# A two-layer CIN in fp32: first loads in smaller parts, chunk 1's layer 0 by tiles into layer 2's bank, other split counts in the last chunk, another order at the end

### Which function is being tuned?

```python
def _cin(x, Ws, bs):                      # x: 512 samples, 32 fields, 32 columns, float32
    B, F, D = x.shape
    h = x
    directs = []
    for i, (W, b) in enumerate(zip(Ws, bs)):          # W0 128x(32*32), W1 128x(64*32), W2 1x(64*32)
        O, H = W.shape[0], h.shape[1]
        z = jnp.einsum('bhd,bmd,ohm->bod', h, x, W.reshape(O, H, F))
        z = jax.nn.relu(z + b[None, :, None])
        if i < n_layers - 1:
            h, direct = (z[:, :O // 2, :], z[:, O // 2:, :])
        else:
            direct = z
        directs.append(direct)
    return jnp.sum(jnp.concatenate(directs, axis=1), axis=-1)     # 512 x 129
```

### Which lines change?

x's tiles are stored in the order X4, four rotated tiles, STACK. Chunk 0's load is three parts, chunk 1's two, and W0's loads are tile 0 and the rest; their order is that of use. Chunk 1's layer 0 is multiplied tile by tile from SBUF and accumulated in `u`, which grows to a whole bank, so that `spare` and `fields4` are free then. POOL makes the remainders of W1 half by half, just ahead of the first granule that uses them. Granule 2 of chunk 0 has two split tiles, granules 1 and 3 of the last chunk have three. At the end `h2` is made in two parts, the transposes stand ahead of the final column, DVE makes `z2` and copies the column, and ACT copies the transposed half.

```diff
-X4, STACK, NEAR = 0, 1, 2
-NEAR_TILES = NEAR + GROUP
+X4, NEAR, STACK = 0, 1, 1 + GROUP
+NEAR_TILES = STACK + 1
...
-OPENING_SPLIT = ((0, 0, 0, 2, 2), (3, 2, 2, 2, 3))
+OPENING_SPLIT = ((0, 0, 2, 2, 2), (3, 2, 2, 2, 3))
+CLOSING_SPLIT = (0, 3, 3, 3, 3)          # used for i == last, where SPLIT = (3, 2, 3, 2, 3) was
...
-        u = psum("u", [P, BLOCKS * FIELDS])
+        u = psum("u", [P, CHUNK])
... sync
-            sp.dma_start(w0a[:, :, :], w0_straight).then_inc(w0_loaded, 16)
-            sp.dma_start(w0b[:, :, :], w0_mirrored).then_inc(w0_loaded, 16)
-            sp.dma_start(xn[:, 0, 0:NEAR + 1, :] ...).then_inc(opening_loaded, 16)
-            sp.dma_start(xn[:, 0, NEAR + 1:, :] ...).then_inc(xn_loaded[0], 16)
+            load_near_part(0, 0, NEAR + 1, opening_loaded[0])
+            load_w0(0, slice(0, 1))
+            load_w0(1, slice(1, T0))
+            load_near_part(0, NEAR + 1, NEAR + 3, opening_loaded[1])
+            load_near_part(0, NEAR + 3, NEAR_TILES, xn_loaded[0])
             sp.dma_start(b0s[:, :], b0).then_inc(b0_loaded, 16)
-            load_near(1)
+            load_near_part(1, 0, NEAR + 1, opening_loaded[2])
+            load_near_part(1, NEAR + 1, NEAR_TILES, xn_loaded[1])
             load_w1(0)
... tensor
-                    layer0(0, spare)
-                    pe.wait_ge(stack_prod_ready, 2)
-                    whole_stack(spare)
+                    opening(1, u)             # four fp32 tiles and the stack, each as it is ready
...
-                    if i == 0 and j == 3:
-                        pe.wait_ge(w_lo_ready, 4)
+                    if i == 0 and j in (2, 3):
+                        pe.wait_ge(w_lo_ready, j + 1)
...
             layer2(pairs - 1)                 # waits for h2's second part at its middle
+            turn(1, pairs + 2)
             pe.wait_ge(z2_ready, 1)
             pe.matmul(fields4[:, 0:4], z2[:, :], pick_bs[:, :], ...).then_inc(z2_final, 1)
-            turn(1, pairs + 2)
... vector
-            opening()                         # chunk 0; chunk 1 by layer0 below, for i == 0
+            sum_w0(0, slice(0, 1))
+            opening(0)                        # adds up the rest of W0 after its first tile
...
+            opening(1)
             for i in range(chunks):
-                if i < last:
+                if 0 < i < last:
                     layer0(number(i, 0), i + 1)
-                if i == 0:
-                    dve.wait_ge(granule_done, 1)
-                    dve.tensor_tensor(first_stack[:, :], xn[0:FIELDS, 1, STACK, :], fields4[0:FIELDS, :], ...)
-                elif i < last:
-                    if i == 1:
-                        dve.wait_ge(h1_ready, 6 * 2)
-                        dve.wait_ge(direct0_ready, 2)
                     dve.tensor_tensor(spare[rows, :], xn[rows, (i + 1) % XN_RING, STACK, :], fields4[rows, :], ...)
...
             use_u(pairs - 1)
-            dve.wait_ge(turned, 2)
-            dve.tensor_copy(res[:, :, HALF:P], acc1[:, 4 * HALF:8 * HALF]...)
+            dve.wait_ge(z2_summed, pairs)
+            dve.tensor_scalar(z2[:, :], z2_in[:, :], b2s[:, :], 0.0, ALU.add, ALU.max)
+            dve.wait_ge(z2_final, 1)
+            dve.tensor_copy(res[:, :, P:P + 1], fields4[:, 0:4]...)
... gpsimd: the subtraction of W1's half j - 2 stands ahead of granule j of chunk 0, j in (2, 3)
... scalar
-            copy_fields(1)
...
-                    if i == 1:
-                        leave_direct0(i)
                     make_stack_hi(i)
-                if i != 1:
-                    leave_direct0(i)
+                leave_direct0(i)
...
-            leave_hidden1(last, acc0)
-            act.activation(z2[:, :], z2_in[:, :], ACT.Relu, bias=b2s[:, :]).then_inc(z2_ready, 1)
-            act.activation(res[:, :, P:P + 1], fields4[:, 0:4]...)
+            leave_hidden1(last, acc0, 2)      # two activations of 256 columns
+            act.wait_ge(turned, 2)
+            act.activation(res[:, :, HALF:P], acc1[:, 4 * HALF:8 * HALF]...)
```

More of the change, by code:

```diff
@@ L45 @@
 U_AFTER = 3
-def split(i, j):
-    return OPENING_SPLIT[i][j] if i < len(OPENING_SPLIT) else SPLIT[j]
 def dve_split(i, j):
@@ L69, in number, with split @@
         return granule(i, j) - (i == last)
+    def split(i, j):
+        if i < len(OPENING_SPLIT):
+            return OPENING_SPLIT[i][j]
+        return CLOSING_SPLIT[j] if i == last else SPLIT[j]
     def splits_to(i, j):
@@ L125, in cin_kernel @@
         spare = psum("spare", [P, CHUNK])
-        u = psum("u", [P, BLOCKS * FIELDS])
+        u = psum("u", [P, CHUNK])
         h1 = psum("h1", [P, 2, CHUNK])
         prod_d = psum("prod_d", [P, DVE_TILES, CHUNK])
-        w0_loaded = sem("w0_loaded")
+        w0_loaded = [sem(f"w0_loaded{part}") for part in range(2)]
         w1_loaded = [sem(f"w1_loaded{half}") for half in range(2)]
@@ L134, in cin_kernel @@
         final_loaded = sem("final_loaded")
-        opening_loaded = sem("opening_loaded")
+        opening_loaded = [sem(f"opening_loaded{part}") for part in range(3)]
         opening_ready = sem("opening_ready")
@@ L193, in load_w1, with load_near_part, load_w0 @@
                 sp.dma_start(w1s[:, some, :], w1[:, some, :]).then_inc(w1_loaded[half], 16)
-            sp.dma_start(w0a[:, :, :], w0_straight).then_inc(w0_loaded, 16)
-            sp.dma_start(w0b[:, :, :], w0_mirrored).then_inc(w0_loaded, 16)
[L198 to L201, removed]
+            def load_near_part(i, first, stop, loaded):
+                sp.dma_start(xn[:, i, first:stop, :].rearrange("p t c -> p (t c)"),
+                             x_near[i * P:(i + 1) * P, first * CHUNK:stop * CHUNK]).then_inc(loaded, 16)
+            def load_w0(part, some):
+                sp.dma_start(w0a[:, some, :], w0_straight[:, some, :]).then_inc(w0_loaded[part], 16)
+                sp.dma_start(w0b[:, some, :], w0_mirrored[:, some, :]).then_inc(w0_loaded[part], 16)
+            load_near_part(0, 0, NEAR + 1, opening_loaded[0])
[3 more added lines that the diff above has]
+            load_near_part(0, NEAR + 3, NEAR_TILES, xn_loaded[0])
             sp.dma_start(b0s[:, :], b0).then_inc(b0_loaded, 16)
-            load_near(1)
+            load_near_part(1, 0, NEAR + 1, opening_loaded[2])
+            load_near_part(1, NEAR + 1, NEAR_TILES, xn_loaded[1])
             load_w1(0)
@@ L272, in layer1, with opening @@
                          (j == 1, j == GRANULES - 1)).then_inc(granule_done, 1)
-            def whole_stack(acc):
+            def opening(i, acc):
+                for t in range(GROUP):
+                    if i == 0 and t < 2:
+                        pe.wait_ge(w0_summed, t + 1)
+                    if t < GROUP - 1:
+                        pe.wait_ge(opening_ready, (GROUP - 1) * i + t + 1)
+                    else:
+                        pe.wait_ge(prod_ready, i + 1)
+                    pe.matmul(acc[:, :], w0a[:, t, :], prod[:, i, t, :], start=t == 0, stop=False)
+                pe.wait_ge(stack_prod_ready, i + 1)
                 pe.matmul(acc[:, :], w0a[0:FIELDS, GROUP, :], first_stack[:, :], start=False,
@@ L281, in layer2 @@
                 for a in range(BLOCKS // 2):
+                    if p == pairs - 1 and a == BLOCKS // 4:
+                        pe.wait_ge(h2_ready, chunks + 1)
                     mm = pe.matmul(u[:, 2 * a * FIELDS:2 * (a + 1) * FIELDS], h2[:, a * P:(a + 1) * P], w2s[:, :],
@@ L293, in turn @@
                 mm.then_inc(turned, 1)
[L295 to L303, removed]
+            opening(0, acc0)
             for i in range(chunks):
                 if i == 0:
-                    layer0(0, spare)
-                    pe.wait_ge(stack_prod_ready, 2)
-                    whole_stack(spare)
+                    opening(1, u)
                 elif i < last:
@@ L375, in layer0, with sum_w0, opening @@
                 dve.wait_ge(xn_loaded[i % XN_RING], near_loads(i))
[L376 to L381, removed]
-                for t in range(GROUP):
-                    if t == 1:
-                        dve.wait_ge(xn_loaded[0], 16)
-                    dve.tensor_tensor(prod[:, 0, t, :], xn[:, 0, NEAR + t, :], xn[:, 0, X4, :],
-                                      ALU.mult).then_inc(opening_ready if t < GROUP - 1 else prod_ready, 1)
+                dve.wait_ge(fields4_ready, i - 1)
+                multiply(n, xn[:, i % XN_RING, NEAR:NEAR + GROUP, :], fields4[:, :])
+            def sum_w0(part, some):
+                dve.wait_ge(w0_loaded[part], 32)
+                dve.tensor_tensor(w0a[:, some, :], w0a[:, some, :], w0b[:, some, :], ALU.add).then_inc(w0_summed, 1)
+            def opening(i):
+                for t in range(GROUP):
+                    if t == 0:
+                        dve.wait_ge(opening_loaded[2 * i], 16)
+                    elif i == 0 and t < GROUP - 1:
+                        dve.wait_ge(opening_loaded[1], 16)
+                    else:
+                        dve.wait_ge(xn_loaded[i], 16)
```

(68 more changed lines are left out.)

### What did one profiled run look like?

One profiled execution on the slowest core, in us unless ns is written; L12 is line 12 of the kernel. 1 busy time (PEld: TensorE's weight loads), 2 busy tenths in 40 slices (PEclk: granted clock), 3 DMA queues, 4 the chain that ended last, 5 costly groups with the idle time before them and its releaser, 6 DMA issues.

```text
span 531.0 us, 5421 instructions
## 1 busy us (share of the span) xinstructions
PE 509.7 (96%) x1886; PEld 345.9 (65%) x1886; DVE 457.9 (86%) x341; ACT 444.4 (84%) x542; POOL 474.5 (89%) x163
## 2 busy tenths in 40 slices
PE   2898999999999999999999999999999999999995
PEld 1255666766667766676777667676766767676674
DVE  2869899898999899898999989899998989999752
ACT  1667999899898989989898998989899898998940
POOL 0366999999999999999999999999999999999880
PEclk9899999999999999999999999999999999999999
DMA  8954534255553435554243555424454542442000
GB/s 307 361 199 195 194 122 183 114 204 197 207 197 114 159 136 207 199 207 188 103 159 155 209 199 207 172 99 160 175 207 197 198 163 101 168 183 90 0 1 20
DMA packets 13275, 88.40 MB, mean 166 GB/s; under 512 B 2113, under 2 KB 4289, under 8 KB 5185
## 3 DMA queue, kind: packets, MB, share of 16 engines
q1 hardware_dynamic: 13248, 88.06, 43.0%
HBM read 87.79 MB, written 0.26 MB: 166 GB/s over the span
## 4 chain that ended last, share of the span: by engine, by line
PE 88%; ACT 3%; DVE 2%; DMA 2%; issue 2%; POOL 0%; SPq 0%; DVEq 0%
PE acc L241 29%; PE acc L259 17%; PE acc L247 17%; PE acc L246 17%; PE u L282 3%; DMA xn<-in_x_near 2%; DVE prod L358 2%; PE acc L255 1%; PE acc L252 1%; PE acc L251 1%; PE acc L320 1%; ACT hi L496 1%; ACT h L521 1%; POOL lo L486 0%; ACT h L535 0%
## 5 line engine op out<-in xcount | busy, mean ns | idle before, releaser
L486 POOL TENSOR_TENSOR lo<-prod,hi 128x1536 fp32r<-128x1536 f32 (+1 forms) x156 | 468.6, 3054 | 21.2 <-ACT hi L496 21.1
L496 ACT ACTIVATE hi<-prod 128x1536 fp32r<-128x1536 f32 (+1 forms) x156 | 200.7, 1304 | 39.2 <-DVE prod L358 36.8
L246 PE MATMUL acc<-hi,w_hi 128*128 128x512 f32 x403 | 221.2, 549 | 0.0
L241 PE MATMUL acc<-prod,w1s 128*128 128x512 f32 x336 | 165.9, 595 | 2.6 <-issue 1.5
L358 DVE TENSOR_TENSOR prod<-xf,h 128x2048 f32<-128x2048 f32 x64 | 146.3, 2285 | 24.4 <-PE acc L259 22.6
L247 PE MATMUL acc<-hi,w_lo 128*128 128x512 f32 x403 | 158.7, 394 | 0.0
L358 DVE TENSOR_TENSOR prod<-xn,h 128x2048 f32<-128x2048 f32 x64 | 129.6, 2026 | 7.3 <-PE acc L259 4.1
L259 PE MATMUL acc<-lo,w_hi 128*128 128x512 f32 x403 | 119.3, 395 | 0.6 <-POOL lo L486 0.6
L246 PEld LDWEIGHTS acc<-hi,w_hi 128*128 128x128 f32 x403 | 76.0, 189 | 48.1 <-issue 36.9
L247 PEld LDWEIGHTS acc<-hi,w_lo 128*128 128x128 f32 x403 | 76.0, 189 | 48.0 <-issue 37.3
L259 PEld LDWEIGHTS acc<-lo,w_hi 128*128 128x128 f32 x403 | 76.1, 189 | 19.4 <-POOL lo L486 1.1
(11 more groups left out here) (52 smaller groups left out, 271.1 us busy)
## 6 DMA issues: line engine op xcount, KB each, us to landing
xn<-in_x_near SPq DMA_DIRECT2D x31, 1536.0 KB, 6.2
xf<-in_x_far SPq DMA_DIRECT2D x32, 1024.0 KB, 6.3
xt<-in_x_cols SPq DMA_DIRECT2D x16, 128.0 KB, 5.7
xn<-in_x_near SPq DMA_DIRECT2D x2, 768.0 KB, 8.2
w1s<-in_w SPq DMA_DIRECT2D x2, 512.0 KB, 13.9
w0a<-in_w_straight SPq DMA_DIRECT2D x1, 320.0 KB, 3.0
w0b_res<-in_w_mirrored SPq DMA_DIRECT2D x1, 320.0 KB, 3.3
out<-w0b_res SPq DMA_DIRECT2D x1, 258.0 KB, 2.5
```

Of the source, the lines that this page charges most:

```text
L241: mm = pe.matmul(acc[:, :], w[t], prod[:, place, t, :], start=closes[0] and t == parts, stop=closes[1] and not parts and t == GROUP - 1)
L246: pe.matmul(acc[:, :], w_hi[t], hi[:, place, t, :], start=False, stop=False)
L486: pool.tensor_tensor(lo[:, place, some, :], prod[:, place, some, :], hi[:, place, some, :].bitcast(F32), ALU.subtract).then_inc(lo_ready, 1)
L496: act.activation(hi[:, n % RING, some, :], prod[:, n % RING, some, :], ACT.Copy).then_inc(hi_ready, 1)
```

### What were the times without the change?

| what | value |
|---|---|
| time, median of 3 runs | 533.04 us (531.02 to 533.04) |
| the profiled execution | 533.04 us; its span 531.0 us |
| PE busy | 509.7 us, 96% of the span |
| POOL busy | 474.5 us, 89% |
| DVE busy | 457.9 us, 86% |
| ACT busy | 444.4 us, 84% |
| chain that ended last | PE 88%, ACT 3%, DVE 2%, DMA 2%, issue 2% |

### What happened to the run time?

Change in run time: -1.4%.

The kernel takes 525.35 us (median of 4 runs, 525.03 to 525.72) against 533.04 us before (531.02 to 533.66, 4 runs): a ratio of 0.9862, 95% interval 0.9835 to 0.989, or 7.7 us. The profiled execution took 525.03 us, its span is 523.1 us, 7.9 us shorter than the one before.

A forecast was written before the change was run, and what follows sets the result against it. TensorE was taken to pace the kernel from about 43 us on, leaving gains only in the opening and tail. The sum was 533.0 - 4.7 - 1.3 = 527.0 us, between 524.0 and 530.5.

The forecast's parts named there:

- 4.7 us at the opening: Opening: chunk 1's layer 1 starts on TensorE 4.7 us earlier, near 38.7 instead of 43.38.
- 1.3 us at the end: Tail: about 0.9 us from transposes and DVE's copy leaving the chain, about 0.4 us from halving the relu.
- the largest term: Opening: with `u` as the bank, DVE's 5.14 us wait until ACT has read `spare` goes.
- the 5.14 us and 1 us: Opening, DVE: 5.14 us of wait gone, about 1 us from the dropped `fields4` copy and finer waits; 6 us.
- what is taken back: Opening: chunk 1's relus staying on ACT and W1's remainders between POOL's first two granules cost 1 to 2 us.
- I let its data land at 15.8 as before: Opening: bytes ahead of chunk 1's last tile are the same, so its data land at 15.8 us, unchanged.
- The middle: From about 43 us on: paced by TensorE, left alone by the change, so no gain counted there.
- 0.9 forecast: Tail: transposes (0.69) and DVE's copy (0.42) leave the chain, against a far smaller copy: about 0.9 us.
- Halving the relu: Tail: halving the 0.68 us relu lets layer 2 start early, worth about 0.4 us.
- The added split tiles: The added split tiles were counted as nothing.
- The way to the other side: Opening: smaller loads land some 6 us later, TensorE at low clock, tail's gain eaten: about 533.5 us; no separate chance.

The follow-up runs named there:

- the first case: First trace of the unchanged kernel before: part of chunk 1's layer 0 ran at a lower clock; that kernel's median was 533.04 us.
- In the second: Second trace of the unchanged kernel before, with a low clock on TensorE between 40 and 46 us: 531.57 us in one run.

### Why was the prediction right?

The prediction was 527.0 us, between 524.0 and 530.5, and faster; 525.35 us was measured. Its sum was 4.7 us at the opening and 1.3 us at the end.

**The main cause: one PSUM bank.** Chunk 1's first-layer result used to lie in the bank that holds the next chunk's stacked product, so DVE stood 5.14 us until ScalarE had read it. With only that result moved to layer 2's bank, the kernel before went from 532.77 to 527.28 us (5.5 us); with only that put back, the changed kernel went from 525.35 to 530.53 us (5.2 us). The prediction named this wait as the largest term, and both directions bear it out: about 5.4 of the 7.7 us.

**How DVE's time reaches TensorE.** The prediction took the 5.14 us and 1 us as 6 us on DVE, less 1 to 2 us for the relus that stay on ScalarE and for W1's remainders. DVE's stacked product came 6.68 us earlier and layer 1 of chunk 1 on TensorE 5.38 us earlier, at 38.00 us against a forecast of 38.7. The difference, 1.3 us, is the size forecast for what is taken back, and the trace after has one new wait of that size: TensorE stands 1.34 us before 28.53, where its code waits for the second half of W1's remainders, which POOL makes from 26.04 to 28.43.

That the two traces agree so well with the forecast is in part luck. In the trace before TensorE worked without a gap from 25.24 to 41.88 us, and from such a late start the wait costs it only 2.7 us (34.16 us from there to the second matmul of a stacked product, against 31.47 with the bank alone moved); in a second trace of the same kernel, with a start at 20.77, it costs 6.2. The 5.2 and 5.5 us of the runs lie between. The 5.38 us came because layer 1 of chunk 0 also started on TensorE at 20.00 instead of 25.24, which the prediction didn't count. Nor does that early start pay by itself: with the bank alone put back it came at 20.06, and DVE's wait then cost TensorE 6.7 us, in gaps of 2.19 and 1.27 us and in a clock that was granted at 0.50 after them. That low clock makes 2.4 us of it: 17.52 us from the first matmul of chunk 1's layer 1 to the second of a stacked product, against 15.08 in the changed kernel. The prediction had no term for it.

**A term that was mis-sized: when the data land.** "I let its data land at 15.8 as before" took one execution for the rule. With the load order of before, the last of chunk 1's data were in use at 15.81, 14.42 and 13.03 us in three executions; with the new order at 14.89, and at 15.23, 15.17 and 14.61 in three variants of it. In the trace after they don't set the pace: the chain that ended last goes from chunk 0's second part of data (in use at 8.43) through its layer 0, ScalarE's relus (from 15.49) and the first half of W1's remainders (POOL, 21.37) to TensorE.

The finer loads start TensorE at 6.07 instead of 9.89 us. With the old loads alone put back the kernel took 526.22 us, 0.9 us more, which the intervals don't separate from none; the chain's rows stand 1.3 us later there (16.80 and 22.67), but 0.9 us later also in a trace with the new loads and the old end (16.40 and 22.28). One product instead of tiles took 526.68, 1.3 us more, with overlapping intervals. How the 0.5 us or so that the whole opening is worth beside the bank divides over loads, tiles and W1's remainders stays open; the order of the remainders wasn't tried alone.

**The middle was not left alone.** The prediction said so, yet it became 1.24 us shorter. Of this 0.62 us is a wait for POOL's remainder at 46.89 us that is gone, a late trace of POOL's 8.87 us of idle time before, and 0.30 us a smaller gap near chunk 4 (1.06 to 0.76 us); the last 0.3 us has no single row.

**The end.** With the old end and old last splits put back the kernel took 526.71 us, 1.4 us more; 1.3 was forecast. From the end of the last reduction to the store's issue it is 1.98 us before and 0.99 after, against 0.9 forecast. Halving the relu was overrated, 0.4 us forecast against 0.2: two halves take 0.83 us where one whole took 0.68, so layer 2 can't end much earlier. The added split tiles, counted as nothing, shortened the last chunk by 0.33 us (0.32 come back with the old splits and end), and from the store's issue to the end of the span it took 0.25 us longer.

**The way to the other side** that was named, loads landing near 22 us with TensorE at a low clock, did not come: data later than 15.3 us were seen only in the kernel before, and in the changed kernel TensorE's fp32 matmuls started 0.43 us apart from 13.31 us on, as at the full clock. The steps named for it, nothing won at the opening and the end's 1.3 us eaten, give 533.0 us; 0.5 us of its 533.5 has no step.

### What carries over to other kernels?

A bank that serves two purposes at a start can cost its whole wait even if the busiest engine shows no gap beside it: look at where that engine waits later, and test by moving the bank alone. A gap of the busiest engine can cost more than its length, if its clock falls behind it. An engine's early start is worth only what the next thing it waits for allows. One trace of an opening is one sample of when DMAs land, so take a landing time as a range.

### What did the runs show of the hardware?

The same loads, in the same order, had the second chunk's 1536 KB in use anywhere from 13.03 to 15.81 us. The times of the kernel before range from 530.39 to 533.66 us; in the one pair of traces, 2.78 us of landing were 1.5 us of span.

In the first case the fp32 matmuls started 0.85 us apart instead of 0.43, off the chain. In the second it cost about 2.4 us: from the first matmul of chunk 1's layer 1 to the second of a stacked product it took 17.85 us, against 16.02 in the first trace, 0.62 of which were a wait. In the changed kernel the matmuls of chunk 0's layer 0 whose weight loads start at 10.92, 11.78 and 12.63 us also stand 0.85 us apart, and from 13.31 on it is 0.43; the profile gives the granted clock as 1.00 there, so early in a kernel the distance of the starts tells more than that column.

The Trainium skill, "TensorE: Matmul & The Clock Gate", section "Wait — 56ns, not 53.3ns?", gives 426.7 ns cold (1.2 GHz) and 215.7 ns warm (2.4 GHz) from start to start for 512 columns. The trace agrees on the ratio; each of the two rows that an fp32 product has here takes twice either figure (0.85 and 0.43 us).
